# Score maxima written negated, the score scale moved into the rotation tables, and ten half batches shifted by VectorE

**Profiler page.** One profiled execution on the slowest core, in us unless ns is written; L12 is line 12 of the kernel. 1 busy time (PEld: TensorE's weight loads), 2 busy tenths in 40 slices (PEclk: granted clock), 3 DMA queues, 4 the chain that ended last, 5 costly groups with the idle time before them and its releaser, 6 DMA issues.

```text
span 853.1 us, 14312 instructions
## 1 busy us (share of the span) xinstructions
PE 749.6 (88%) x5024; PEld 618.8 (73%) x5024; DVE 687.9 (81%) x1115; ACT 375.6 (44%) x998; POOL 460.3 (54%) x422
## 2 busy tenths in 40 slices
PE   5769897667689999999999999999989998999693
PEld 5648795556577787878778787877878787787571
DVE  6797898896987869687786968778696877869897
ACT  4577695544335234343523434352343434334332
POOL 4863555653657356354735635473564547354245
PEclk9889999789989999999999999999999999999886
DMA  8000000004030201201020120102012010000002
GB/s 303 2 0 2 1 1 13 19 19 151 10 136 4 73 2 49 74 0 49 0 74 0 49 74 0 49 0 74 0 49 74 0 49 6 7 0 25 1 3 96
DMA packets 9518, 32.80 MB, mean 38 GB/s; under 512 B 1296, under 2 KB 1424, under 8 KB 7056
## 3 DMA queue, kind: packets, MB, share of 16 engines
q1 hardware_dynamic: 9104, 31.37, 10.4%
q0 software_dynamic: 384, 1.05, 0.4%
HBM read 30.32 MB, written 2.10 MB: 38 GB/s over the span
## 4 chain that ended last, share of the span: by engine, by line
PE 55%; DVE 28%; issue 14%; DMA 1%; POOL 1%; ACT 0%; DVEq 0%; SPq 0%; POOLq 0%
PE bank L324 16%; PE bank L326 15%; PE bank L325 15%; PE bank L520 5%; DVE rope_s_sb L1252 4%; DVE rope_s_sb L1251 4%; DVE pT2l_sb L1386 1%; DVE mx_sb L1294 1%; DVE pT1l_sb L1326 1%; DVE rot_sb L1248 1%; DVE stat_sb L1159 1%; DVE xn_sb L1168 1%; DMA wq_raw_sb<-wq 1%; DVE vdl_sb L1262 1%; PE bank L439 1%
## 5 line engine op out<-in xcount | busy, mean ns | idle before, releaser
L324 PE MATMUL bank<-xTh_sb,wqh_sb 128*128 128x512 f32 (+1 forms) x320 | 123.3, 385 | 2.8 <-DVE rope_s_sb L1252 2.5
L325 PE MATMUL bank<-xTl_sb,wqh_sb 128*128 128x512 f32 (+1 forms) x320 | 121.2, 379 | 0.0
L326 PE MATMUL bank<-xTh_sb,wql_sb 128*128 128x512 f32 (+1 forms) x320 | 121.1, 379 | 0.0
L324 PE MATMUL bank<-woh_sb,o2h_sb 128*128 128x512 f32 x256 | 103.7, 405 | 2.6 <-DVE o2l_sb L1268 2.6
L325 PE MATMUL bank<-wol_sb,o2h_sb 128*128 128x512 f32 x256 | 101.4, 396 | 0.0
L326 PE MATMUL bank<-woh_sb,o2l_sb 128*128 128x512 f32 x256 | 101.2, 395 | 0.0
L651 ACT ACTIVATE q2h_sb<-rot_sb 128x512 bf16<-128x512 f32 x64 | 40.4, 631 | 137.3 <-DVE rot_sb L1255 137.3
L1255 DVE TENSOR_TENSOR rot_sb<-rot_sb,rope_s_sb 128x512 f32<-128x512 f32 x80 | 85.6, 1070 | 3.4
L1075 POOL TENSOR_TENSOR s_sb<-s_sb,rs_sb 128x512 f32<-128x512 f32 x30 | 30.7, 1046 | 94.0 <-DVE rs_sb L1382 94.0
L943 POOL TENSOR_TENSOR wol_sb<-wo_raw_sb,woh_sb 128x512 fp32r<-128x512 f32 x36 | 46.2, 1319 | 53.9 <-ACT woh_sb L651 53.9
L324 PEld LDWEIGHTS bank<-xTh_sb,wqh_sb 128*128 128x128 f32 x320 | 61.8, 193 | 14.7 <-DVE rope_s_sb L1252 2.2
(11 more groups left out here) (219 smaller groups left out, 2420.3 us busy)
## 6 DMA issues: line engine op xcount, KB each, us to landing
wq_raw_sb<-wq SPq DMA_DIRECT2D x9, 1024.0 KB, 7.4
wo_raw_sb<-wo SPq DMA_DIRECT2D x8, 1024.0 KB, 4.8
wv_raw_sb<-wv SPq DMA_DIRECT2D x9, 256.0 KB, 2.7
wk_raw_sb<-wk SPq DMA_DIRECT2D x9, 256.0 KB, 3.4
x_sb<-x SPq DMA_DIRECT2D x8, 256.0 KB, 7.2
wq_raw_sb<-ctxT SPq DMA_DIRECT2D x2, 1024.0 KB, 5.1
out<-x_sb SPq DMA_DIRECT2D x8, 256.0 KB, 2.0
s_sb<-mask SPq DMA_DIRECT2D x4, 128.0 KB, 4.7
```

The source lines that it names most:

```text
L324: nc.tensor.matmul(o, lhs[0], rhs[0], start=first, stop=False)
L325: nc.tensor.matmul(o, lhs[0], rhs[1], start=False, stop=False)
L326: return nc.tensor.matmul(o, lhs[1], rhs[0], start=False, stop=last)
```

**Timings so far.**

- time, median of 3: 854.26 us (853.38 to 854.91)
- span of the profiled execution: 853.1 us
- busy over the span: PE 88%, DVE 81%, POOL 54%, ACT 44%
- busy from 140 to 160 us, of 20.00: PE 11.78, DVE 17.95, ACT 11.41, POOL 13.04
- first and last start of L1296: 31.6 and 179.4 us
- duration of L1296, min / median / max: 170 / 568 / 4446 ns
- L783, an exponential / its sum: 335 / 229 ns (medians)

**Computes.**

```python
q = q * cos + _rotate_half(q) * sin          # 32 heads of 16
k = k * cos + _rotate_half(k) * sin          # 8 key heads
att = jnp.einsum('bhgqd,bhkd->bhgqk', qg, k) / math.sqrt(D_HEAD)
att = jnp.where(causal, att, -jnp.inf)
probs = jax.nn.softmax(att, axis=-1)
ctx = jnp.einsum('bhgqk,bhkd->bhgqd', probs, v)
```

**Modification.** The maximum is reduced with negation straight into the shift; the multiply by the scale goes. The scale 1/4 is put as 1/2 into both rotation tables, once, so that query and key carry it, and the exponentials take scale 1.0. The subtraction of the maxima becomes an addition of the negated ones, and waits for the reduction. The second half of ten batches (1, 3, 5, 7, 9, 11 to 15) is shifted and summed by VectorE, where it was that of seven (3, 7, 11 to 15).

```diff
-SCALE1, SCALE2 = D1 ** -0.5, D2 ** -0.5
+HALF_SCALE1, SCALE2 = D1 ** -0.25, D2 ** -0.5
...
         def shifted_by_act(n):
-            return 2 if n < B - QB and n % QB < 3 else 1
+            return 2 if n < B - QB and n % 2 == 0 else 1
...
                                 t = nc.scalar.activation(s1[n % 3][:, c, g, :], SC[c][:, g * T:(g + 1) * T], ACT.Exp,
-                                                         bias=shift[:, n % 2, c, g:g + 1], scale=SCALE1,
+                                                         bias=shift[:, n % 2, c, g:g + 1], scale=1.0,
                                                          accum_out=sm[:, n % 2, c, g:g + 1])
...
-                            nc.scalar.activation(o, o, ACT.Exp, scale=SCALE1).then_inc(a1.exp, 1)
+                            nc.scalar.activation(o, o, ACT.Exp, scale=1.0).then_inc(a1.exp, 1)
...
             dve.wait_ge(const_ld, 16)
+            did(ts(const[:, C_COS:C_KM], const[:, C_COS:C_KM], HALF_SCALE1, None, ALU.mult), trig)
+            settled(trig)
             for n in range(NROPE):
                 rotate1(0, n)
...
                     dve.wait_ge(a1.score, 2 * n + c + 1)
-                    did(nc.vector.tensor_reduce(mx[:, n % 2, c, :], sc[c], AX.X, ALU.max), a1.s_self)
-                    settled(a1.s_self)
-                    ts(shift[:, n % 2, c, :], mx[:, n % 2, c, :], -SCALE1, None, ALU.mult).then_inc(a1.shifted, 1)
+                    nc.vector.tensor_reduce(shift[:, n % 2, c, :], sc[c], AX.X, ALU.max, negate=True).then_inc(a1.shifted, 1)
...
                 if n < B and shifted_by_act(n) == 1:
-                    dve.wait_ge(a1.tr, 2 * (n - 3) + 2)
-                    tt(s1[n % 3][:, 1, :, :], sc[1], bcast(mx[:, n % 2, 1, :], T, 2), ALU.subtract).then_inc(a1.score_free, 1)
+                    if n >= 3:
+                        dve.wait_ge(a1.tr, 2 * (n - 3) + 2)
+                    else:
+                        dve.wait_ge(wo_lo, 4)
+                    dve.wait_ge(a1.shifted, 2 * n + 2)
+                    tt(s1[n % 3][:, 1, :, :], sc[1], bcast(shift[:, n % 2, 1, :], T, 2), ALU.add).then_inc(a1.score_free, 1)
```

More of the change, by code:

```diff
@@ L206, in build @@
         pos_self, row_T, table = sem("pos_self"), sem("row_T"), sem("table")
-        cap_self = sem("cap_self")
+        cap_self, trig = sem("cap_self"), sem("trig")
         q_norm, q_self, q_round, q_int, q_T, q_Tc, q_mm, q_w, with_bias, scaled = (
```

**Forecast.** In self attention no engine was taken as full for long; the chain of waits alternates between VectorE and TensorE. Terms -13 + 2 - 1 + 0.5, about -11.5 us from 853.1, gave 842.5 us, between 833 and 849.5.

**Effect.** Run time went down by 1.3%.

The changed kernel takes 842.89 us (841.91 to 844.51, 4 runs) where the kernel before takes 854.09 us (853.38 to 854.91, 4 runs): a ratio of 0.9866, 95% interval 0.9851 to 0.9881. Timed again beside the kernel before it gave 843.2 us against 854.79 us, 0.9865 (0.9841 to 0.9890).

What follows compares the result with a forecast made beforehand.

Steps and rivals of the forecast that it cites:

- The multiply waits for GpSimd's operations: Self attention, VectorE's small multiply at L1296: held until GpSimd's operations end; 24 took 23.7 us, 0.17 us each at best.
- 13 us come back from the multiply: Self attention: deleting all 32 multiplies returns 75% of some 17.5 us of holds on the chain, 13 us.
- Why not all comes back: Self attention: of 17.5 us of holds, 75% returns; other waits for TensorE, transposes and GpSimd's products lie right behind.
- The strongest way to be slower: The hold passes to VectorE's reciprocal or normalization, with 4.1 us and the table operation on top: 858 us; slower, chance 0.03.
- Three more half batches on VectorE, +2 us: Self attention: VectorE shifts and sums three more half batches, 4.1 us of work, of which perhaps half shows, 2 us.
- ScalarE's relief, -1 us: Self attention: ScalarE has 11.6 us less work, but is busy 65 to 80% and mostly off the chain; about 1 us back.
- The tables: Near 20 us: scaling the rotation tables costs one small operation, under 1 us, entered as +0.5 us.

**Why the prediction was right, and which of its terms were off.**

The main cause is the deleted multiply of 128x8 elements, and of it not the work but the form: a multiply with source and destination in SBUF is held while GpSimd works. With the multiply alone put back into the changed kernel the time was 856.0 us against 855.5 us of the kernel before, all the gain gone; with a reduction over an axis of length one in its place, same data and same waits, it was 843.8 us. The 32 multiplies took 27.0 us, 0.17 us each at best, so some 21.6 us of it was holding.

- **The multiply waits for GpSimd's operations: right.** In the kernel before, 26 of the 32 multiplies took more than 0.2 us, and each ended 0.02 to 0.04 us after a GpSimd operation did. The prediction read this from one multiply that was held to the end of a whole row of them (158.7 us; 162.4 us in the kernel with the multiply back). That is the long kind: four of the 26 holds, 13.0 of the 27.0 us; the other 22 lasted to the end of one operation. The Trainium skill says in "SBUF — State Buffer", section "Who interferes with whom", that a `tensor_scalar` in a 2-port mode takes the port pair that VectorE shares with GpSimd for the whole instruction, that the other engine then "**fully blocks**", and that a `tensor_reduce` never contends on trn2. The traces agree on both forms: 170 to 4441 ns for the multiply, 160 to 163 ns for the reduction in its place.
- **13 us come back from the multiply: right in kind, too small for the step that was priced.** With ten half batches shifted by VectorE the multiply is worth 12.2 us between the two kernels that differ in the form alone, and 12.8 us from the multiply back to the changed kernel (856.0 - 843.2). But the prediction took its 13 us off the kernel before, where seven are, and there the change without the three more half batches gained 855.5 - 839.7 = 15.8 us.
- **Why not all comes back: one path was overlooked.** The prediction cut 17.5 us of holds on the chain of waits (13.4 + 3.8 = 17.2 us by the trace) by a quarter because TensorE, the transposes and GpSimd's products lie right behind. A hold also passes to VectorE's own next operation with two SBUF inputs, the low part of the value blocks: it went from 12.5 to 23.6 us. The strongest way to be slower had named this passing on, but as total, and to the reciprocal or the normalization. The reciprocal was not held (0.25 us each before and after), and the normalization not more than before (7.3 and 6.7 us). With the value blocks made from one SBUF operand, their subtraction left out, the kernel took 831.5 us: 11.7 us more of such holds lay on the path, some of which were there before the change. How much of the quarter is due to them and how much to the waits that the prediction named, no run separates. The same section of the Trainium skill has this form as well: a VectorE instruction with two SBUF inputs contends with a GpSimd instruction that reads SBUF. The trace agrees, with 204 ns at best and 3189 ns at most for 64x64 elements.
- **Three more half batches on VectorE, +2 us, and ScalarE's relief, -1 us: mis-sized.** The two came to 1 us net and measured 3.5 us in the changed kernel (839.7 us with seven, 843.2 us with ten; about 5 us by the ratios to the kernel before), near the 4.4 us that VectorE's additions and sums grew. Beside the multiply the same trade moved nothing that the runs can tell (855.6 against 854.8 us, ratio interval 0.9992 to 1.0020). ScalarE's busy time fell by 5.5 us over the kernel and not by the 11.6 us forecast, which laid each exponential (0.335 us) and its sum (0.229 us) end to end. In the trace of the kernel before they overlap, and one pair starts about 0.29 us after another (40.40, 40.69, 40.98 us). ScalarE's share there was also wider than the 65 to 80% named, 57 to 82% of the stretches of 20 us from 40 to 180 us. What this relief bought in time no run isolates. Why the trade costs nothing beside the multiply is not settled: a possible reading is that VectorE's added work there used up time in which the multiply would have been held anyway.
- **The tables: right, as a small term.** The scaling takes 0.22 us. The first maximum came 0.8 us later, but it came 0.5 us later too in the kernel before with ten half batches alone, which has no scaling. Later stages started 10.7 us earlier and kept their lengths to within 0.2 us.

The total of -11.5 us, 842.5 us forecast, against 842.9 us measured, is closer than its terms deserve, and that is luck. From the kernel before, the change with seven half batches gave -15.8 us and the three more half batches +3.5 us, about -12.3 us together (-11.5 by the ratios); the prediction had -13 + 0.5 and +1. Two terms were too small, in opposite directions, and nearly cancelled.

TensorE's granted clock, as a share of its full 2.4 GHz, does not by itself explain the result. From 120 to 140 and 140 to 160 us it was 0.91 and 0.83 in the kernel before, and 1.00 and 1.00 in the changed one; but in the kernel with the reduction in two steps it was 0.91 and 0.91 in those stretches, and that kernel took 843.8 us all the same.

**What to carry to other kernels.**

When GpSimd is busy beside VectorE, look at the minimum and the maximum beside the median of every small VectorE operation. One that takes 0.17 us at best and 4.4 us at most is held, and here folding it into the reduction ahead, or writing it as a reduction, was worth far more than its own length. A hold that is taken away from one operation can fall on the next one of a form that is held, as some 11 us did here, so follow it there before counting the gain. A change of two parts is to be timed in parts: here one part alone would have given 15.8 us, and the other took 3.5 us of it back.

**What the runs showed that was not expected.**

- How long a hold lasts differs, for the same operation. In the kernel before, 22 of the 26 held multiplies came in at the end of one GpSimd operation, before the next, 0.07 to 0.9 us longer than at best. Four, all after 140 us, waited to the end of the row: the one that started at 154.30 us waited through four operations, back to back (154.67 to 158.70 us), for 4.4 us. In the changed kernel the value blocks did the same three times after 140 us. What sets the long holds apart no run isolates.
- A negating reduction over an axis of length one does the work of a small multiply by -1 in 161 ns, and was not held once in 32 times.
- The holds that stayed in the changed kernel were worth about as much as the whole change gained: 11.7 us by the run with one SBUF operand, though the subtraction was left out there.
